# A Mamba block and a routed expert layer on one core: every second scan unit's product with C by way of a transpose, softplus spread over GpSimd and ScalarE, norms by pairs, router logits ahead of the shared expert

## The edit

In the scan, every second unit (all even ones but the last) is "turned": instead of VectorE's product with C, TensorE transposes h by eight blocks of 128 tokens into banks 4 and 5, ScalarE copies each block back to SBUF scaled by C (one number per token, now one per partition), and TensorE multiplies the copy with an identity, which turns it back and adds it to y. The softplus of the next block has other steps on other engines and at other units. In the front, products are ordered by halves of the tokens, and dt's row reaches all partitions by a DMA. After the scan, norms go by pairs of token tiles with their scales on ScalarE, the logits come ahead of most of the shared expert, and the shared expert's down product is written with tokens on partitions, so that its sums aren't transposed. The tile loop stays, with ScalarE subtracting a mean from the residual (`shift_x2`) in eight of its tiles.

```diff
+def turned(u):
+    return u % 2 == 0 and u < UNITS - 2
+def softplus_at(u):                     # after which turned unit which steps of softplus run
+    q, k = divmod(u, NS)
+    if k >= 10:
+        return q + 2, {10: (0,), 12: (1,), 14: (2, 3)}[k]
+    if q == 0:
+        return 1, {0: (0,), 2: (1, 2), 4: (3, 4), 6: (5,), 8: ()}[k]
+    return q + 1, {0: (4,), 2: (5,), 4: (), 6: (), 8: ()}[k]
...
 TensorE, front
-                    for k in range(KD):
-                        for n, (w, r) in enumerate(((winh, xnh), (winh, xnl), (winl, xnh))):
+                    for n, (w, r) in enumerate(((winh, xnh), (winh, xnl), (winl, xnh))):
+                        for k in range(KD):
...
+            pe.wait_ge(s_conv, NH)
+            in_proj(3)
+            pe.wait_ge(s_conv, 2 * NH)
+            x_proj(0)
             pe.wait_ge(s_winl, 2)
             in_proj(NQ)
+            x_proj(1)
+            x_proj(2)
+            x_proj(3, [0])
+            x_proj(3, [1])
...
 TensorE, scan
+            def turn_h(u):
+                pe.wait_ge(s_scan, u + 1)
+                if u:
+                    pe.wait_ge(s_hc, direct_upto(u - 1))
+                for t in range(NT):
+                    mm = nc.tensor.transpose(ps[:, 4 + t // TPH, t % TPH * P:(t % TPH + 1) * P],
+                                             hs[:, u % 4, t * P:(t + 1) * P], idn[:])
+                    if t % TPH == TPH - 1:
+                        mm.then_inc(s_tr, 1)
+            def y_add_turned(u):
+                if u % NS == 0 and u:
+                    pe.wait_ge(s_yz, u // NS)
+                for t in range(NT):
+                    if t % TPH == 0:
+                        pe.wait_ge(s_ev, 2 * turned_upto(u) - 1 + t // TPH)
+                    mm = nc.tensor.matmul(ps[:, 6 + t // TPH, t % TPH * P:(t % TPH + 1) * P],
+                                          hct[:, u // 2 % 2, t * P:(t + 1) * P], idn[:],
+                                          start=(u % NS == 0 and t % TPH == 0), stop=False, skip_group_check=True)
+                mm.then_inc(s_y, 1)
-            for q in range(NQ):
-                for k in range(4):
-                    u = NS * q + k
-                    c_bcast(k, (s_hc, u) if u else (s_c3, 1))
...
+            for u in range(1, UNITS - 3, 2):
+                if u % NS == NS - 1:
+                    y_add(u)
+                    turn_h(u + 1)
+                else:
+                    turn_h(u + 1)
+                    y_add(u)
+                if u % NS in (3, 5, 7, 9):
+                    y_skip(u // NS, (u % NS - 3) // 2)
+                c_bcast(u + 2)
+                y_add_turned(u + 1)
...
 ScalarE, scan
+            def turned_times_c(u):
+                if u >= 4:
+                    act.wait_ge(s_y, u - 3)
+                for t in range(NT):
+                    if t % TPH == 0:
+                        act.wait_ge(s_tr, 2 * turned_upto(u) - 1 + t // TPH)
+                    ins = nc.scalar.activation(hct[:, u // 2 % 2, t * P:(t + 1) * P],
+                                               ps[:, 4 + t // TPH, t % TPH * P:(t % TPH + 1) * P], ACT.Copy,
+                                               scale=token_c[:, t, u % NS:u % NS + 1])
+                    if t % TPH == TPH - 1:
+                        ins.then_inc(s_ev, 1)
+            for u in range(0, UNITS - 2, 2):
+                turned_times_c(u)
+                block_of, steps = softplus_at(u)
+                if block_of < NQ:
+                    softplus(block_of, steps)
+                decay(u + 3)
+                if u + 4 < UNITS:
+                    decay(u + 4)
...
 GpSimd, scan
             def low_bits(q):
-                pool.wait_ge(act_sp, 5 * q + 5)
-                nc.gpsimd.tensor_scalar(sp_w[:], sp_w[:], 1.0, None, ALU.subtract).then_inc(s_w1, 1)
-                pool.wait_ge(s_w1, q)
-                nc.gpsimd.tensor_tensor(sp_exp[:], sp_w[:], sp_exp[:], ALU.subtract).then_inc(s_cor, 1)
+                pool.wait_ge(act_sp, softplus_steps(q) + 6)
+                nc.gpsimd.tensor_tensor(sp_exp[:], sp_w[:], sp_exp[:], ALU.add).then_inc(s_cor, 1)
...
+                    if q + 1 < NQ:
+                        if k == (8 if q else 10):
+                            low_bits(q + 1)
+                        if k == (10 if q else 11):
+                            corrected(q + 1)
+                        if k == (11 if q else 12):
+                            make_dt(q + 1)
+                        if k == 14:
+                            make_dtu(q + 1)
...
 VectorE, scan
+            for u in range(UNITS):
+                scan(u)
+                if u and not turned(u - 1):
+                    times_c(u - 1)
+                if u % NS == 1 and u > 1:
+                    gate_y(u // NS - 1)
...
 VectorE, after the scan
+            attn_sum(0)
+            make_x2(0)
+            attn_sum(1)
+            norm2_scales(0)
+            make_x2(1)
+            attn_sum(2)
+            norm2_scales(1)
+            make_x2(2)
+            x_low(0)
+            attn_sum(3)
+            norm2_scales(2)
+            x_low(1)
+            make_x2(3)
+            x_low(2)
+            norm2_scales(3)
...
+            x_low(3)
...
 TensorE, after the scan
+            transpose_xf(2)
+            logits(0)
+            gate(0)
+            up(0)
+            transpose_xf(3)
+            gate(1)
+            logits(1)
+            idle(4, 0)
+            transpose_scores()
+            idle(4, 0)
+            up(1)
+            gate(2)
+            up(2)
+            shared_down(0)
+            gate(3)
+            up(3)
+            shared_down(1)
+            ranks()
+            gate(4)
+            up(4)
+            shared_down(2)
+            gate(5)
+            up(5)
+            shared_down(3)
             pe.wait_ge(s_sg, LEAD)
             keep_warm(WARM_INDEX, GATE_BANK[0], idn[:], P)
             slot_tokens()
             tile_experts()
-            transpose_sums(1)
+            shared_down(4)
+            shared_down(5)
...
 SyncE, expert loads
-            for e in range(SECOND_E, THIRD_E):
-                load_expert(e)
-            sp.wait_ge(s_tp3, NT)
-            for e in range(THIRD_E, E):
+            for e in range(SECOND_E, E):
                 load_expert(e)
```

More of the change, by code:

```diff
@@ L105, with turned_upto, direct_upto, softplus_steps @@
 NPAR = OFF_EPS + 1
+UNITS = NS * NQ
+def turned(u):
+    return u % 2 == 0 and u < UNITS - 2
+def turned_upto(u):
+    return sum(turned(v) for v in range(u + 1))
+def direct_upto(u):
+    return u + 1 - turned_upto(u)
+def softplus_at(u):
[5 more added lines that the diff above has]
+    return q + 1, {0: (4,), 2: (5,), 4: (), 6: (), 8: ()}[k]
+def softplus_steps(q):
+    return 5 + 6 * (q - 1) if q else 0
+def b_piece(n):
+    return sum(b <= n for _, b in B_PIECES)
 def build(nc, x, w_in, params, w_out, e_bias, w_shared, w_exp, ident_d, sel_row_d, sel_c_d, sums_d, iotas_d, out):
@@ L254, in build @@
         s_bw = sem("b_rows_stored")
-        s_bbc = sem("b_broadcast")
+        s_bbc = [sem(f"b_broadcast{k}") for k in range(len(B_PIECES))]
         s_out = sem("out_stored")
@@ L423, in _ @@
             load_expert(EARLY_E)
+            rows_t = rows_d.rearrange("(t p) c -> p t c", p=P)
+            for g in range(NH):
+                ts = slice(g * TPH, (g + 1) * TPH)
+                sp.wait_ge(s_xf, TPH * (g + 1))
+                sp.dma_start(rows_t[:, ts, 0:D], xn2[:, ts, :]).then_inc(s_rows, 16)
             sp.wait_ge(s_u, LEAD)
@@ L511, in _ @@
-            x_proj(1)
-            pe.wait_ge(s_conv, 3)
             in_proj(NQ + 1)
[L514 to L521, removed]
             in_proj(NQ + 2)
-            pe.wait_ge(s_conv, NQ)
+            pe.wait_ge(s_conv, NH * NQ)
@@ L545, in y_add @@
                 mm.then_inc(s_y, 1)
-            keep_warm(WARM_SOFTPLUS, 0, xc[:, 0, 0:HALF], HALF).then_inc(s_warm, 1)
-            pe.wait_ge(s_z, NQ)
-            for q in range(NQ):
-                for k in range(4):
-                    u = NS * q + k
-                    c_bcast(k, (s_hc, u) if u else (s_c3, 1))
[L553 to L568, removed]
+            def turn_h(u):
+                pe.wait_ge(s_scan, u + 1)
+                if u:
+                    pe.wait_ge(s_hc, direct_upto(u - 1))
+                for t in range(NT):
[3 more added lines that the diff above has]
+                        mm.then_inc(s_tr, 1)
@@ L577, in y_add_half, with transpose_xf @@
             def y_add_half(h):
-                pe.wait_ge(s_hc, NS * NQ + h)
+                pe.wait_ge(s_hc, direct_upto(UNITS - 1) + h)
                 nc.tensor.matmul(ps[:, 6 + h, :], idn[:], hs[:, 3, h * HALF:(h + 1) * HALF], start=False, stop=True,
                                  skip_group_check=True).then_inc(s_y, 1)
+            def transpose_xf(g):
+                for t in range(g * PAIR, (g + 1) * PAIR):
+                    pe.wait_ge(s_xf, t + 1)
+                    for k in range(KD):
```

(220 more changed lines are left out.)

490 lines of the change are left out of this document (246 added, 244 removed).

## The computation

```python
def mamba(x):                                    # x is already layer-normed
    xn = x * rsqrt(mean(x * x) + EPS) * norm_w
    x_inner, z = split(xn @ in_proj_w.T, 2)
    xc = silu(causal_conv4(x_inner) + conv_b)
    x_ssm = xc @ x_proj_w.T                      # 16 of B, 16 of C, 1 of dt
    dt = softplus(x_ssm[..., -1:] * dt_w[:, 0] + dt_b)
    A = -exp(A_log)
    def step(h, inp):                            # over the 256 tokens of a sequence
        dt_t, B_t, C_t, u_t = inp
        h = exp(dt_t[..., None] * A) * h + (dt_t * u_t)[..., None] * B_t[:, None, :]
        return h, sum(h * C_t[:, None, :], -1) + D_param * u_t
    y = scan(step, 0, (dt, B, C, xc)) * silu(z)
    return y @ out_proj_w.T + x

def ffn(x):                                      # x is already layer-normed
    combine = route(sigmoid(x @ router_weight.T), e_bias)    # top 4 of 8 groups, top 8 experts
    acc = sum_e combine[:, e] * ((silu(x @ Wg[e].T) * (x @ Wu[e].T)) @ Wd[e].T)
    return acc + (silu(x @ sWg.T) * (x @ sWu.T)) @ sWd.T

x = x + layernorm(mamba(layernorm(x)))
x = x + layernorm(ffn(layernorm(x)))
```

## Where the time went without the edit

| | us |
|---|---|
| median of 3 runs | 623.95 (622.64 to 630.25) |
| the profiled execution | 622.67 |
| its span | 620.9 |

### Its profile

One profiled execution on the slowest core, in us unless ns is written; L12 is line 12 of the kernel. 1 busy time (PEld: TensorE's weight loads), 2 busy tenths in 40 slices (PEclk: granted clock), 3 DMA queues, 4 the chain that ended last, 5 costly groups with the idle time before them and its releaser, 6 DMA issues.

```text
span 620.9 us, 9357 instructions
## 1 busy us (share of the span) xinstructions
PE 525.6 (85%) x2673; PEld 284.3 (46%) x2673; DVE 488.7 (79%) x930; ACT 302.3 (49%) x421; POOL 382.4 (62%) x277
## 2 busy tenths in 40 slices
PE   6997877677767767799899889999999999999484
PEld 5753333222223322257578634555545554555273
DVE  6969999999999999978787346777767676667365
ACT  3669424533632323321734545666666666666212
POOL 1706999799699967430220346777777776777343
PEclk9998899999999999999999989999999999999889
DMA  7027300000000000089116395333333332333193
GB/s 211 1 90 316 144 1 1 0 1 0 1 0 1 0 0 0 0 300 367 51 42 235 91 388 208 96 107 100 90 100 106 101 105 94 105 100 97 57 417 140
DMA packets 21546, 66.14 MB, mean 107 GB/s; under 512 B 5468, under 2 KB 8970, under 8 KB 20988
## 3 DMA queue, kind: packets, MB, share of 16 engines
q1 hardware_dynamic: 10572, 38.57, 16.5%
q0 software_dynamic: 7680, 21.51, 11.2%
q10 hardware_dynamic: 3248, 5.51, 2.4%
HBM read 54.75 MB, written 12.91 MB: 109 GB/s over the span
## 4 chain that ended last, share of the span: by engine, by line
PE 25%; issue 13%; DVE 12%; DMA 9%; POOL 8%; ACT 1%; DVEq 1%; SPq 1%; POOLq 0%; ACTq 0%
PE ps L764 8%; PE ps L787 6%; DMA xg<-token_rows,gidx 5%; DVE hs L1348 4%; POOL dbu L1112 3%; DMA yall<-expert_rows 3%; DVE hs L1342 3%; POOL xg L1184 3%; PE ps L777 2%; PE ps L615 2%; POOL expert_rows L1191 2%; PE ps L751 2%; PE ps L657 2%; PE ps L573 1%; DMA expert_rows<-yb,sidx 1%
## 5 line engine op out<-in xcount | busy, mean ns | idle before, releaser
L1112 POOL TENSOR_TENSOR dbu<-dtu,bbc 128x1024 f32<-128x1024 f32 x63 | 147.8, 2373 | 35.1 <-DVE dtu L1358 21.7
L1342 DVE TENSOR_TENSOR_SCAN hs<-ps,dbu 128x1024 f32<-128x1024 f32 x64 | 146.0, 2282 | 1.5 <-ACT ps L920 1.0
L920 ACT ACTIVATE ps<-dt,a_sb 128x1020 f32<-128x1020 f32 x64 | 71.2, 1114 | 124.4 <-DVE hs L1342 124.1
L1048 ACT COPY second<-wexp 128x1216 f32 x80 | 96.5, 1206 | 56.7 <-PE ps L787 56.6
L543 PE MATMUL ps<-hs,idn 128*128 128x512 f32 x252 | 121.9, 606 | 1.6 <-DVE sz L1352 1.6
L1191 POOL DMA_INDIRECT expert_rows<-yb,sidx x80 | 81.2, 1015 | 50.8 <-issue 30.1
L764 PE MATMUL ps<-wexp,xt 128*64 x320 | 109.2, 463 | 1.9 <-ACT xt L1034 1.2
L764 PE MATMUL ps<-second,xt 128*64 128x352 f32 x320 | 109.3, 464 | 0.0
L1184 POOL DMA_INDIRECT xg<-token_rows,gidx x80 | 78.1, 977 | 48.6 <-issue 19.8
L531 PE MATMUL ps<-c,selc 96*128 96x512 bf16 x128 | 39.8, 394 | 57.4 <-DVE hs L1348 57.4
L787 PE MATMUL ps<-wexp,hT 88*64 x320 | 86.4, 393 | 0.0
(11 more groups left out here) (214 smaller groups left out, 780.7 us busy)
## 6 DMA issues: line engine op xcount, KB each, us to landing
wexp<-w_exp SPq DMA_DIRECT2D x32, 608.0 KB, 10.3
bbc<-b_scratch SPq DMA_DIRECT2D x4, 2048.0 KB, 7.1
yall<-expert_rows SPq DMA_DIRECT2D x8, 512.0 KB, 12.5
yall<-expert_rows ACTq DMA_DIRECT2D x8, 512.0 KB, 12.9
xg<-token_rows,gidx POOLq DMA_INDIRECT x80
expert_rows<-yb,sidx POOLq DMA_INDIRECT x80, 2.4
wraw<-w_shared SPq DMA_DIRECT2D x3, 384.0 KB, 3.5
x_sb<-x SPq DMA_DIRECT2D x2, 512.0 KB, 4.4
```

Source lines behind the costliest of these rows:

```text
L920: nc.scalar.activation(dst, src, ACT.Exp, scale=sc).then_inc(s_da, 1)
L1048: nc.scalar.copy(second[:, j % WBUF, :], wexp[:, bass.ds(at, WE)]).then_inc(s_sec, 1)
L1112: nc.gpsimd.tensor_tensor(dbu[:, slot, :], dtu[:, q % 2, :], src, ALU.mult).then_inc(s_dbu, 1)
L1342: nc.vector.tensor_tensor_scan(hs[:, slot4, :], pair(slot2), dbu[:, slot4, :], 0.0, ALU.mult, ALU.add).then_inc(s_scan, 1)
```

## Timing with the edit

Change in run time: -4.0%.

| | before | changed |
|---|---|---|
| median of 4 runs, us | 623.56 (622.64 to 630.25) | 600.52 (598.66 to 601.08) |
| profiled execution, us | 622.67 | 601.08 |
| its span, us | 620.9 | 599.3 |

The ratio on record is 0.960, 95% interval 0.953 to 0.967: faster by 4%. By the medians that is 23 us, where some 34 had been forecast (590 us).

A forecast was written before the change was run, and what follows sets the result against it. The scan was taken to be bound by VectorE, then after the change by VectorE and GpSimd together. 624 - 22 (scan) - 8 (scan to tiles) - 3 (front) = 591, taken as 590 us, range 574 to 608.

The forecast's parts named there:

- VectorE and GpSimd are full together, the stage takes 195 us, 22 less.: Scan stage: with 31 units' C product off VectorE, both engines stay full and late arrivals cost time; 195 us, 22 less.
- its 20 operations had been put at 47.4: GpSimd in each of the scan's first three blocks: dbu plus four softplus and dtu operations, 20 x 2.37 = 47.4 us.
- Two units had been put at 5.76 us of VectorE's time: Scan: a pair of units costs VectorE two scans and one product with C, 5.76 us instead of about 6.8.
- The 31 us for VectorE alone: Scan: the gain from VectorE's cheaper pairs of units taken alone, before GpSimd's load was considered; 31 us.
- ScalarE fits, at most 5.3 us a pair.: Scan: ScalarE's two decays and eight small copies for a pair take at most 5.3 us, with softplus making some units late.
- the 256-column copy that had been named as their bound: Scan, ScalarE: each of the eight small copies was put below the 0.38 us of a 256-column copy.
- The serial loop through the shared banks: Scan: turn, copies, C's broadcast, product and scan run serially, about 7.6 us a pair; scan 236, kernel some 640 us; slower 0.04.
- the 11 us that were forecast elsewhere: Outside the scan: 8 us less from scan to tiles and about 3 us less at the front.
- From scan to tiles 8 us less.: After the scan: paired norms, shifts on ScalarE, no second turning and earlier routing bring the gathers forward by about 8 us.
- The front (3 us): Before the scan: the projection of x, 3.6 us for its last eight matmuls, is spread earlier; about 3 us less.

## Review

### Why the forecast was right in direction and 10 us too large

- **Main cause of the gain.** In 31 of 64 scan units the product with C went from VectorE to a transpose on TensorE and scaled copies on ScalarE. VectorE was full in that stage (214.7 of 217 us). Its work there fell by 34 us and the stage from 216.9 to 192.0 us. With all units direct again, and the rest of the change kept, the scan took 215.2 us and the kernel 621.6 instead of 600.5: 23 us of the scan's 25 are the turned units.
- **"VectorE and GpSimd are full together, the stage takes 195 us, 22 less."** It took 192.0. The mechanism held in the second and third block of the scan: they took 46.5 and 45.8 us, with GpSimd busy for 46.4 and 45.7 of them, where its 20 operations had been put at 47.4. But VectorE lost only 1.2 and 0.6 us there, and 9.1 in the first block, which took 58.2 us. There GpSimd stands for 5.59 us until ScalarE has finished its softplus steps, and then alternates softplus steps with dbu, the scan's input, so that a scan gets its dbu only every 4.6 us. Waits for dbu make up 6.1 of the 9.1 us, and waits for ScalarE's decays, with softplus steps among them as the prediction had said, 2.6. With two of GpSimd's four softplus steps left out (dt then lacks its lowest bits) the first block took 50.5 us, the scan 183.0 and the kernel 587.4. How much of the first block is the pause and how much the steps was not settled: one step put a unit later shortened the block by 1.4 us.
- **That 195 lay so near 192.0 is in part luck.** Two units had been put at 5.76 us of VectorE's time, the sum of single records; back to back, each operation starts some 0.08 us before the record of the last one ends, and two units took 5.50 us. By the prediction's own figures 32 pairs and three gating products come to some 188 us of VectorE's work, so that 195 leaves 7 for late arrivals; measured were 180.4 us of work and 11.6 of idling. The 31 us for VectorE alone also set 5.76 us of records against 6.8 us by the window; its work fell by 34.3.
- GpSimd pays double for such steps: softplus's last sum takes 2.36 us on it and 1.23 us on VectorE, for the same 128 x 1024 elements. The Trainium skill, "GPSIMD Engine Reference", section 4.1, says that elementwise operations with two inputs are about twice as slow there as on VectorE; the trace agrees, at 1.93.
- **"ScalarE fits, at most 5.3 us a pair."** It fitted. The copies of 128 columns took 384 ns each by their own records, no less than the 256-column copy that had been named as their bound, but eight back to back took 2.17 us. In the last block, which has no softplus, a pair of units ran at 5.50 us, VectorE's own time. The serial loop through the shared banks, named as the strongest way to a slower kernel at 7.6 us a pair, did not set the pace. (Its 640 us took the longer scan alone and left out the 11 us that were forecast elsewhere.)
- **"From scan to tiles 8 us less."** This step failed: the stretch took 83.7 us instead of 76.8. Two things were missed. First, the new order gains nothing here at equal clock. With TensorE's gaps filled by dummy products, so that its clock stayed full, the stretch took 76.5 us. Routing began 4.6 us earlier than in the kernel before, but then took 3.4 us longer to VectorE's first one-hot, the start of the index work, and from there to the first tile 1.0 longer. By the timelines that is because all six of the shared expert's products on VectorE now run between the routing's steps, where three had, and two of the shared expert's down products stand ahead of the first tile; no run put them elsewhere. The forecast had counted the earlier start and not what was moved behind it. Second, 7.2 us went with TensorE's clock, which the forecast left out. The clock was low in three places: 0.57 and 0.58 at 264 to 272 us, after TensorE had idled for 3.8 us; 0.70 at 280 to 284, after 1.8 us; and, for longest, 0.50 at 308 to 320 us. The third lay in the one-hot products (the matmuls that give each expert its rows), where eight products and their fillers took 2.1 us instead of 1.64. From the first one-hot on VectorE to the first tile the changed kernel took 24.3 us, the filled one 19.8, so 4.5 of the 7.2 us lie there. Filled, the kernel took 593.9 us.
- 0.50 is 1.2 of 2.4 GHz. The Trainium skill, "TensorE: Matmul & The Clock Gate", Part 1, shows these two states of the clock and says that recent activity chooses between them. The rows agree on the states: intermediate values stand only in slices where the clock changes (by slices of 1 us, 0.74 at 305 to 306 us, then 0.50 up to 322). They don't settle what chose in the one-hot products.
- **The front (3 us)** came about as forecast, 4.0; which part of the change there brought it was not tested. The tile stage (238.3 and 238.8 us) stayed.

### What to carry to other kernels

When the full engine of a stage is relieved, add up the others by order of arrival and not only by totals: in this kernel the first of four rounds, where the helpers start late and all side work falls into few slots, lost 9.1 of the 11.6 us that VectorE idled. Moving work out of the way of a chain of steps helps only if it does not land between later steps of the same chain; look at what now stands in the gaps. And after a change to the order of a stage read TensorE's granted clock by slices: 7 us went with it here.

### What was not expected of the hardware

The clock of the one-hot products is fickle. With the same products, the same fillers and the same wait of 0.81 us ahead of them, the changed kernel ran them at half clock in its profile, while a version whose scan had one GpSimd step moved, and in which only the times of the instructions differ, ran them at full clock in its own. That version ran on another chip than the other experiments; but one with two GpSimd steps left out in the scan, on their chip, kept the full clock there too (its four runs have mean clocks of 0.969 to 0.980, the changed kernel's 0.953 to 0.961). What tips it is open. Filling three gaps removed the two earlier dips as well, which both of those versions still have (0.59 at 256 to 260 us with the steps left out, 0.66 at 264 to 268 with the step moved), and its four runs have mean clocks of 0.973 to 0.983. Whether it was the fillers that kept the clock up in the one-hot products was not settled, since two versions kept it there without them.
